# Content-adaptive sharpening: coefficient planes stored rotated by row, one spread product for a group, and no join of the stores between blends

**Profile.** The page is one execution under the profiler, slowest core; times in us unless marked ns, Lnnn a source line. Parts: engine busy times, 40 slices in busy tenths (PEclk is TensorE's granted clock), DMA queues, the critical chain, the costliest instruction groups (busy, mean ns, idle before and its releaser), DMA issues. The chain is left out here.

```text
span 2423.1 us, 50555 instructions
## 1 busy us (share of the span) xinstructions
PE 2232.9 (92%) x16832; PEld 1804.3 (74%) x16832; DVE 1493.4 (62%) x2651; ACT 1002.2 (41%) x2145; POOL 1253.5 (52%) x1133
## 2 busy tenths in 40 slices
PE   8999999999898889899989888879988897998997
PEld 4555555555798889745579888879988887998987
DVE  1334355343887677525388667767876775876876
ACT  1222222222354455422245444545544553554554
POOL 1000699969398622279029849425987721322322
PEclk9999999999899999999999999999999998999999
DMA  9999999999999999999989999998999998999996
GB/s 388 356 344 343 364 365 375 359 375 346 246 392 374 333 385 360 394 382 357 341 260 391 371 323 369 388 371 296 363 397 337 355 361 287 383 371 372 365 367 277
DMA packets 235541, 859.39 MB, mean 355 GB/s; under 512 B 20416, under 2 KB 29632, under 8 KB 170816
## 3 DMA queue, kind: packets, MB, share of 16 engines
q1 hardware_dynamic: 114112, 420.88, 48.6%
q0 software_dynamic: 40832, 292.04, 30.8%
q10 hardware_dynamic: 80384, 143.68, 18.5%
HBM read 564.49 MB, written 292.03 MB: 353 GB/s over the span
## 5 line engine op out<-in xcount | busy, mean ns | idle before, releaser
L511 PE MATMUL bank<-band,shared 128*128 128x140 f32 x9728 | 1375.9, 293 | 52.2 <-ACT out_rows L613 46.5
L511 PEld LDWEIGHTS bank<-band,shared 128*128 128x128 f32 x9728 | 1252.4, 195 | 58.8 <-ACT out_rows L613 26.5
L613 ACT COPY out_rows<-bank 128x420 f32<-128x420 f32 (+1 forms) x1792 | 806.9, 466 | 771.3 <-PE bank L511 584.8
L762 DVE STREAM_TRANSPOSE shared<-x_rows 128x768 f32<-128x768 f32 (+1 forms) x896 | 795.5, 888 | 0.2 <-issue 0.2
L749 DVE TENSOR_TENSOR band<-bank,const_sb 128x420 f32<-128x420 f32 x768 | 443.0, 577 | 380.8 <-PE bank L496 367.2
L931 POOL TENSOR_TENSOR out_rows<-out_rows 128x504 f32<-128x504 f32 x248 | 316.5, 1277 | 582.2 <-ACT out_rows L613 574.6
L404 PE MATMUL bank<-x_rows,comp_sb 128*64 128x512 f32 x2048 | 499.7, 609 | 13.2 <-DMA x_rows<-x 12.7
L496 PE MATMUL bank<-kw_strip,spread_sb 128*128 128x126 bf16 (+3 forms) x2688 | 310.0, 223 | 101.6 <-DMA kw_strip<-coefs 84.5
L569 ACT COPY shared<-bank 128x512 f32<-128x512 f32 x256 | 149.5, 585 | 598.5 <-PE bank L404 580.7
L870 POOL TENSOR_TENSOR norm<-norm,const_sb 128x16 f32<-128x16 f32 (+3 forms) x128 | 373.1, 2915 | 7.4
L418 PEld LDWEIGHTS bank<-gen_sb,shared 128*128 128x128 f32 x2048 | 250.2, 191 | 165.1 <-issue 145.4
(11 more groups left out here) (49 smaller groups left out, 795.1 us busy)
## 6 DMA issues: line engine op xcount, KB each, us to landing
x_rows<-x SPq DMA_DIRECT2D x256, 1024.0 KB, 8.0
out<-out_rows POOLq DMA_DIRECT2D x120, 2048.0 KB, 14.3
x_rows<-x SPq DMA_DIRECT2D x256, 512.0 KB, 16.8
x_rows<-x ACTq DMA_DIRECT2D x256, 512.0 KB, 14.1
kw_strip<-coefs SPq DMA_DIRECT2D x120, 80.0 KB
planes<-map_rows ACTq DMA_DIRECT2D x96, 96.0 KB, 6.6
out<-out_rows POOLq DMA_DIRECT2D x4, 2304.0 KB, 13.4
out<-out_rows POOLq DMA_DIRECT2D x4, 1792.0 KB, 14.2
```

The source lines that it names most:

```text
L511: last = nc.tensor.matmul(o[:, :, b * ZC:b * ZC + cols], turned[r][:, b, c * P:(c + 1) * P], band[r][:, b, :, 0:cols], start=True, stop=Tr ...
L613: nc.scalar.copy(out_rows[buf][:, c, :, t * GROUP_COLS:t * GROUP_COLS + cols], blend_ps[(2 * (j * GROUPS + t) + c) % OUT_BANKS][:, 0:OR * ...
L762: nc.vector.transpose(turned[(j * GROUPS + t) % RING][:, 0:n].rearrange("p b c -> p (b c)"), bass.AP(x_rows[j % SLOTS], PAD + t * GROUP_CO ...
```

**Starting point.**

- time before, median of 3: 2421.74 us (2418.47 to 2422.53)
- the profiled execution: time, span: 2424.92 us, 2423.1 us
- busy share of the span: PE 92%, PE weight load 74%, VectorE 62%, ScalarE 41%, GpSimd 52%
- DMA: 859.39 MB, mean 355 GB/s
- granted TensorE clock, mean: 0.969
- blends: the first spread product at 623.6 us; the last at 2406.3 us

**Reference program.**

```python
compressed = jnp.einsum('bchw,oc->bohw', x, w_comp)                 # 256 -> 64 channels
logits = conv3x3(compressed, w_gen) + b_gen                         # 64 -> 9
kw = softmax(logits, axis=1).reshape(B, H, W, K, K) * hamming2d()
kw = kw / (kw.sum(axis=(-1, -2), keepdims=True) + 1e-08)
kw = jnp.transpose(kw, (0, 3, 4, 1, 2)).reshape(B, KK, H, W)
xp = jnp.pad(x, ((0, 0), (0, 0), (1, 1), (1, 1)), mode='reflect')
agg = 0
for i in range(3):
    for j in range(3):
        agg = agg + xp[:, :, i:i + H, j:j + W] * kw[:, i * K + j][:, None]
return x + (x - agg)
```

**Modification.** The 27 planes are ordered by kernel row first (kernel row i, piece, kernel column), and in DRAM the kernel-row blocks of image row h are turned by h modulo 3. Ten consecutive rows then need the same 0/1 matrix, which depends on the strip alone, and one product of up to 420 columns replaces three. GpSimd's store of a chunk becomes five groups of partitions (three classes of rows modulo three up to 126, and the two last rows alone), each of one or two stores; these take five steps in place of one. After a blend nothing waits for all stores; ScalarE's copies wait for the store and the carry of their own buffer, across the border of two blends too.

```diff
-CARRIES = 2 * (STRIPS - 1) + 1
+CARRIES = 2 * (STRIPS - 1)
+WHOLE_ROWS = P // K * K
+COEF_ROWS = [slice(a, WHOLE_ROWS, K) for a in range(K)] + [slice(a, a + 1, 1) for a in range(WHOLE_ROWS, P)]
...
-            for phase in range(K):
+            for turn in range(K):
                 for part in range(PARTS):
-                    spread[part * KK + (r - phase + 2) % K * K + s % K, phase, r * IC + s] = 1
+                    spread[(r + turn + 1) % K * KK + part * K + s % K, turn, r * IC + s] = 1
...  def spread(img, m, j, t):
-            for phase in range(K):
-
-                rows = len(range(phase, OR, K))
-                src = bass.AP(kw[j % KW_BUFS], phase * KW_PITCH + t * GROUP_COLS,
-                              [[OR * KW_PITCH, P], [ZC, len(blocks)], [K * KW_PITCH, rows], [1, cols]])
-                dst = bass.AP(o, phase * ZC, [[512, P], [OR * ZC, len(blocks)], [K * ZC, rows], [1, cols]])
-                last = nc.tensor.matmul(dst, spread_sb[:, phase, :], src,
-                                        start=True, stop=True, skip_group_check=True)
+            src = bass.AP(kw[j % KW_BUFS], t * GROUP_COLS,
+                          [[OR * KW_PITCH, P], [ZC, len(blocks)], [KW_PITCH, OR], [1, cols]])
+            dst = bass.AP(o, 0, [[512, P], [OR * ZC, len(blocks)], [ZC, OR], [1, cols]])
+            last = nc.tensor.matmul(dst, spread_sb[:, j * SR % K, :], src,
+                                    start=True, stop=True, skip_group_check=True)
...  def collect(img, m, j, t):
-            if t == 0 and not (in_first(m) and j < OUT_BUFS):
+            reused = img > 0 or not in_first(m) or j >= OUT_BUFS
+            if t == 0 and reused:
                 act.wait_ge(stored[buf], ...)
-            if is_first(m, j):
-                if t == 0:
-                    act.wait_ge(carried, CARRIES_BEFORE + img * CARRIES)
-            elif not (in_first(m) and j < OUT_BUFS) and t in (0, HALF_GROUPS):
+            if reused and t in (0, HALF_GROUPS):
                 part = int(t > 0)
-                act.wait_ge(carried, ...)
+                if not in_first(m) or j >= OUT_BUFS:
+                    act.wait_ge(carried, ...)
+                elif j == (STRIPS - 2) % OUT_BUFS:
+                    act.wait_ge(carried, CARRIES_BEFORE + (img - 1) * CARRIES + (2 * (STRIPS - 2) + part + 1))
...  def chunk(img, chunk_of_image, opens, goes_on):
-            nc.gpsimd.dma_start(
-                coefs[bass.ds(img, 1)].rearrange("n q h w -> h (n q) w")[ht * P:(ht + 1) * P, :, w0:w0 + cols],
-                pieces[:, :, 0:cols]).then_inc(coefs_stored, 16)
-            yield
+            for rows in COEF_ROWS:
+                turn = (ht * P + rows.start) % K
+                mine = pieces[rows, :, 0:cols]
+                dst = coefs[bass.ds(img, 1)].rearrange("n q h w -> (n h) q w")[
+                    ht * P + rows.start:ht * P + rows.stop:rows.step, :, w0:w0 + cols]
+                for i, end, to in ((0, K - turn, turn), (K - turn, K, 0)):
+                    if i < end:
+                        nc.gpsimd.dma_start(dst[:, to * KK:(to + end - i) * KK], mine[:, i * KK:end * KK])\
+                            .then_inc(coefs_stored, 16)
+                yield
...  def blend(img, steps):
-            for b in range(OUT_BUFS):
-                pool.wait_ge(stored[b], 16 * STORES_OF[b] * (img + 1))
-            nc.gpsimd.tensor_tensor(spare[:], spare[:], numbers[:, 0:1], ALU.mult).then_inc(carried, 1)
```

More of the change, by code:

```diff
@@ L88 @@
 CHUNKS = (H // P) * len(CHUNK_COLS)
+WHOLE_ROWS = P // K * K
+COEF_ROWS = [slice(a, WHOLE_ROWS, K) for a in range(K)] + [slice(a, a + 1, 1) for a in range(WHOLE_ROWS, P)]
+COEF_STORES = [sum(1 + (0 < (ht * P + rows.start) % K) for rows in COEF_ROWS) for ht in range(H // P)]
 assert STRIPS == TILES and STRIPS % SLOTS == 0 and QROWS * IC == Q and 0 < LAST_COLS <= ZC
@@ L166, in build @@
     primer = sb("primer", [P, 32])
-    spare = sb("spare", [P, 1])
     at = 0
@@ L232, in group, with coef_stores @@
         return img * IMAGE_GROUPS + s * GROUPS + t
+    def coef_stores(chunks):
+        return sum(COEF_STORES[n % CHUNKS // len(CHUNK_COLS)] for n in range(chunks))
     def cols_of(t):
@@ L337, in first_kw @@
             if j == 0:
-                sp.wait_ge(coefs_stored, 16 * CHUNKS * (img + 1))
+                sp.wait_ge(coefs_stored, 16 * coef_stores(CHUNKS * (img + 1)))
                 sp.wait_ge(cleared, 1)
@@ L602, in collect @@
             buf = j % OUT_BUFS
-            if t == 0 and not (in_first(m) and j < OUT_BUFS):
+            reused = img > 0 or not in_first(m) or j >= OUT_BUFS
+            if t == 0 and reused:
                 act.wait_ge(stored[buf], 16 * (img * STORES_OF[buf] + m * (LOOP_STRIPS // OUT_BUFS) + j // OUT_BUFS))
-            if is_first(m, j):
-                if t == 0:
-                    act.wait_ge(carried, CARRIES_BEFORE + img * CARRIES)
-            elif not (in_first(m) and j < OUT_BUFS) and t in (0, HALF_GROUPS):
+            if reused and t in (0, HALF_GROUPS):
                 part = int(t > 0)
-                act.wait_ge(carried, CARRIES_BEFORE + img * CARRIES + m * (2 * LOOP_STRIPS) + (2 * (j - OUT_BUFS) + part + 1))
+                if not in_first(m) or j >= OUT_BUFS:
+                    act.wait_ge(carried, CARRIES_BEFORE + img * CARRIES + m * (2 * LOOP_STRIPS) + (2 * (j - OUT_BUFS) + part + 1))
+                elif j == (STRIPS - 2) % OUT_BUFS:
+                    act.wait_ge(carried, CARRIES_BEFORE + (img - 1) * CARRIES + (2 * (STRIPS - 2) + part + 1))
             for c in range(CH):
@@ L905, in chunk @@
             if n:
[L906 to L909, removed]
+                pool.wait_ge(coefs_stored, 16 * coef_stores(n))
+            high, mid, low = (pieces.rearrange("p (i part j) w -> p part i j w", i=K, part=PARTS)[:, part, :, :, 0:cols]
+                              for part in range(PARTS))
+            nothing = number("0", cols).unsqueeze(1).unsqueeze(2).to_broadcast((P, K, K, cols))
+            whole_coef = coef[:, :, 0:cols].rearrange("p (i j) w -> p i j w", i=K)
+            rest = weighed[:, :, 0:cols].rearrange("p (i j) w -> p i j w", i=K)
             step(nc.gpsimd.tensor_tensor(high, whole_coef, nothing, ALU.add))
@@ L958, in _ @@
         pool.wait_ge(const_in, 32)
-        nc.gpsimd.memset(spare[:], 0.0)
         def at_once(steps):
@@ L971, in _ @@
         blend(3, iter(()))
+        for b in range(OUT_BUFS):
+            pool.wait_ge(stored[b], 16 * STORES_OF[b] * images)
 _INS = ["x", "w_comp", "w_gen", "b_gen", "const"]
```

**Forecast.** The prediction took DMA to set most of the blends, TensorE's sequence only part. From 2421.7 us it subtracted 12 us for the spread products and 22 us for the join, giving 2388 us, range 2352 to 2412.

**After the run.** Faster: a run takes 0.95% less time than it did.

| | before | after |
|---|---|---|
| median, six runs each on one chip | 2422.14 us (2418.47 to 2426.1) | 2399.97 us (2390.47 to 2404.56) |
| ratio, 95% interval | | 0.9905 (0.9884 to 0.9927) |
| the profiled execution: time, span | 2424.92 us, 2423.1 us | 2399.45 us, 2397.7 us |
| TensorE busy; granted clock | 2232.9 us; 0.969 | 2198.8 us; 0.962 |
| GpSimd busy | 1253.5 us | 1318.7 us |

The account below looks back on a forecast made before the run.

Parts of the forecast that it names:

- the picture of the blends: In the four blend stages, DMA sets most of the length at 366 GB/s, 11.8 us per strip; TensorE's sequence only part.
- the two parts that the sum counted: In the blends, fewer spread products, 12 us gained; at the borders, no wait for all stores, 22 us gained.
- the part that was counted as a cost: On GpSimd, eight or nine coefficient stores a chunk instead of one: some 100 us over 16 chunks, on a half idle engine.
- the join: Between blends, ScalarE stood 30.9 us in all before GpSimd's shared wait; 25 us of missing traffic, 22 us expected back.
- The rival, that a blend without a pause starts badly in any case: Follow-up's rival: with output stores halved, worse prefetch gives back part of the gap, time within 8 us of 2252.6; no chance given.
- The single product: In the blends, two of three spread products go: about 0.1 us per group, at most 90 us, 12 us counted.
- the saving would mostly turn into waiting: In the blends, TensorE's saved time mostly becomes more waiting for coefficients; 12 us counted as gained.
- The argument that DMA sets the blends: In the blends, a strip moves about 4.33 MB, 11.8 us at 366 GB/s, against about 11.0 us on TensorE.
- The DMA share of 1.03: In a stretch inside a blend, DMA moved 366 GB/s at this share, given beside the claim that DMA sets most of it.
- The feared side: In refining blends, split stores finish late or hold up output stores and carries, GpSimd gates ScalarE: about 2445 us; slower 0.07.
- The late end of the last chunk: Before the last blend, the last chunk ends some four strips later; 15 us of landing still fits.

**Why the prediction was right, and which terms were not.**

The forecast was 2388 us, in a range of 2352 to 2412; measured were 2399.97 against 2422.14 us before, 22.2 us less where 34 were forecast. The direction and the picture of the blends held; the sum put the gain in the wrong place. That the time fell well inside the range is partly luck: with GpSimd's stores of the coefficients left whole, the two parts that the sum counted gave 8 to 9 us together (ratios 0.9961 and 0.9956), which from 2422 us is 2411 to 2413 us, the very edge of the range.

**The main cause of the gain is the part that was counted as a cost.** The change stores a chunk of coefficients with eight instructions on GpSimd in place of one. The forecast saw in them only some 100 us of GpSimd's time, absorbed because GpSimd waits. That much was right: 128 stores took 91.6 us in place of 16 of 1.68 us, and GpSimd was busy 65 us longer. Missed was that this split makes the blends themselves shorter. The kernel before with this split alone, three products and the join kept, took 2398.9 us against 2412.4, 0.9939 of it (0.9920 to 0.9959), 13.5 us less. The kernel after with its stores whole again lost 8.1 us against its twin with split stores on the same chip (both without the turn of the blocks in DRAM). Over eight profiled executions the blends in which GpSimd stores coefficients were 16.5 us shorter with split stores, while the last blend, in which it stores none, differed by 3 us. With one product and no join, TensorE waited 97.5 and 108.0 us for coefficient strips in the two kernels with split stores, and 123.8 and 120.6 us in the two with whole ones.

How the split works is open. It makes each store about an eighth as large, and it also puts the issue of a chunk into five steps among GpSimd's other work, so the second and third chunks come 16 to 34 us later within their blend (at 844.4 us in place of 826.9 for the second one of the first blend). Nothing was run that has one without the other. A single store lands sooner, after a median of 10.4 us with the split alone in place of 15.2 us, but it is a smaller one; the chunk as a whole lands later, 19.6 us after its first issue instead of 15.2.

The Trainium skill, Perfetto Trace Analysis, section DMA Optimizations, says that splitting DMAs can let some start sooner, "If DMA engines are generally idle". Here it paid though the DMA share was about 1.0 throughout.

**The join was mis-sized, 22 us forecast, 7 measured.** After each blend GpSimd waited for all output stores before ScalarE could go on. The forecast took the low rates of two slices of the profile, 296 and 287 GB/s against 366, for missing traffic that would all return. The first of these slices begins only at 1635.6 us, behind its gap; the slice that holds the gap moved 371 GB/s. About 23 us' worth of traffic is missing there, but at the end of the gaps and behind them (245 and 101 GB/s, then 179 and 97 in stretches of 10 us), where TensorE already works again. The gaps did shrink, from 15.7 and 15.6 us to 5.2 and 5.9 (the rest of the wait is for the store that frees ScalarE's first buffer). Yet with the join taken out alone the kernel gained 7 us (0.9975, 0.9960 to 0.9989). The blends pay: among the profiled kernels with split stores, the four blends took 1509.3 and 1505.5 us in sum with the join and 1524.2 and 1519.1 us without it. The reading is that a pause lets the loads run ahead, and that without it TensorE waits for them later. The profiles of the kernel before and of the join taken out alone don't show it (1534.7 and 1534.0 us), but the first is from a chip on which the kernel before is 9 us slower. That it is the DMA traffic that takes the gain back was shown by cutting the output stores to one channel half: there the join cost 17.9 us of time for 20.6 us of gaps, and the four blends together were as long with it as without it, within 0.1 us. The rival, that a blend without a pause starts badly in any case, falls with that.

**The single product was a third mis-sized term, and again the saving was mostly lost.** Forecast were 0.1 us per group, of which 12 us in all would be kept. The group went from 1.68 to 1.62 us, so 0.06 us. It shows when DMA has room: with half the output stores the spacing of strips fell from 10.6 to about 10.25 us, 41 us in all, and the time, with the split stores, by 38.7 us. (The 10.6 us is also TensorE's own time for a strip, for which the forecast had 11.0.) With whole output stores little is left. Where the coefficient stores were whole and the join gone, adding the single product took the ratio from 0.9975 to 0.9961 and 0.9956, 3 to 5 us with intervals of about as much. Where the stores were split and the join kept, it went from 0.9939 to 0.9944, nothing. Instead TensorE waits 97.5 us for coefficient strips where it waited 84.5, and the stretch in blend 1 moves 366 GB/s before and after. This step of the forecast, that the saving would mostly turn into waiting, was right. A part may be lost on the clock: the mean granted clock was 0.967 to 0.968 in the kernel before, 0.970 with the join taken out alone and with the split alone, and 0.963 to 0.967 in the five kernels with one product and whole output stores. How much time that took was not separated from the waits.

**The argument that DMA sets the blends was right, but one of its supports was not.** The DMA share of 1.03 was read as a sign of saturation. With half the output stores the share is 1.01 to 1.03 too, at 311 and 305 GB/s, with TensorE 98% busy and no wait for coefficient strips. What carries the argument is the waits, and the time that falls when bytes are taken away. The Trainium skill, Perfetto Trace Analysis, section Identifying the Most-Contended Engine, advises to judge DMA by HBM utilization, which is its throughput, and not by its occupancy; this case's runs agree.

**The feared side.** The forecast feared that the split stores finish late or hold up GpSimd's other work. The late end of the last chunk, forecast to fit still, did: its last store is issued at 1951.9 us in place of 1925.2, and blend 3 starts 29 us sooner than before. ScalarE waited 19.8 us for GpSimd's additions where it waited 8.8 before, but between 8.5 and 16.6 us in the other three kernels with split stores and between 6.0 and 14.6 us in the other three with whole ones, so this is not clearly the split's doing, and the split paid all the same.

The parts do not add up exactly. Each alone, the split gave 13.5 us and the join 7 us, 20.5 of the 22.2 us. But on the chip where the split alone gave 13.5 us, the single product and the missing join gave only 3.8 us more (without the turn of the blocks), from -1.9 to 6.8. Neither the product's own share in the kernel as it stands nor the two together can be told from zero there.

**What to carry to other kernels.**

Where DMA holds the kernel up, time saved on an engine or at a join comes back only in part, so size a change by what it does to the transfers: take a part of the bytes away as a test, and see whether the saving appears. Look at every edit of a transfer as a change of its own. Here cutting one store of 850 KB into eight that need more issue time gave 13.5 us alone, while the two changes that the profile made look large gave 8 to 9 us together without it. A DMA share near 1 is no proof of a limit; waits for landings and GB/s against a run with fewer bytes are.

**What the runs showed of the hardware that was not expected.**

In every blend of every kernel the step from strip 15 to strip 16, where the loop over strips returns to its start, is slow: 16.4 to 24.9 us in the kernel before and 16.2 to 25.0 us after, beside median strips of 10.4 to 11.9 us, and 16.7 to 21.3 us in the kernels with half the output stores too, where it is the longest step of every blend. With whole output stores single other steps are as long, up to 20.3 us after. In blend 1 before, ScalarE's wait there is put down to no engine and no transfer of data:

```profile
1431.93 2.16 ACT L613 COPY out_rows<-bank 128x420 f32<-128x420 f32 x5 [9.88 <-issue]
```

In that time it issued two loads, which took 1.74 us. That the engines wait for instructions there is a guess from the place; no run changed the loop.
